# Seven experts' down projections with both weight parts in one 512-column product, and a reordered last layer norm

**Profiler page.** The page is one execution under the profiler, slowest core; times in us unless marked ns, Lnnn a source line. Parts: engine busy times, 40 slices in busy tenths (PEclk is TensorE's granted clock), DMA queues, the critical chain, the costliest instruction groups (busy, mean ns, idle before and its releaser), DMA issues.

```text
span 419.6 us, 9151 instructions
## 1 busy us (share of the span) xinstructions
PE 407.9 (97%) x3611; PEld 330.9 (79%) x3611; DVE 325.7 (78%) x608; ACT 239.7 (57%) x463; POOL 175.0 (42%) x106
## 2 busy tenths in 40 slices
PE   8999999999999999999999999999799999999997
PEld 7787767676678787776666766677699999999997
DVE  5589688888876888768997776557559899998883
ACT  5776464445545545454455766526477947767650
POOL 1566008888575666348887698206000000000000
PEclk9999999999999999999999999999989999999999
DMA  6962000000000000010003000797004626650000
GB/s 209 278 189 62 0 2 2 2 2 0 2 2 2 1 2 2 2 51 2 2 2 102 2 2 2 278 377 243 2 0 150 209 72 215 215 211 1 2 2 25
DMA packets 19737, 30.63 MB, mean 73 GB/s; under 512 B 2480, under 2 KB 16048, under 8 KB 19696
## 3 DMA queue, kind: packets, MB, share of 16 engines
q1 hardware_dynamic: 19616, 29.79, 21.3%
q0 software_dynamic: 80, 0.26, 0.2%
HBM read 29.79 MB, written 0.26 MB: 72 GB/s over the span
## 4 chain that ended last, share of the span: by engine, by line
PE 90%; DVE 4%; ACT 2%; POOL 1%; issue 1%; DVEq 0%; POOLq 0%
PE bank L1463 15%; PE bank L1448 12%; PE bank L1353 11%; PE bank L1330 7%; PE bank L1701 6%; PE bank L1702 6%; PE bank L1706 6%; PE bank L1363 4%; PE bank L1723 3%; PE bank L1724 3%; PE bank L1726 3%; PE bank L1557 2%; PE bank L1338 2%; ACT v L710 1%; PE bank L1280 1%
## 5 line engine op out<-in xcount | busy, mean ns | idle before, releaser
L963 DVE TENSOR_REDUCE mx<-bank 128x1 f32<-128x512 f32 (+1 forms) x144 | 87.5, 658 | 17.5 <-PE bank L1363 17.2
L1019 DVE TENSOR_TENSOR ering<-bank,mb 128x512 f32<-128x512 f32 (+1 forms) x128 | 79.4, 664 | 20.6 <-PE bank L1448 15.9
L761 ACT ACTIVATE ering<-ering 128x512 f32<-128x512 f32 (+1 forms) x128 | 74.3, 614 | 22.4 <-DVE ering L1019 22.3
L627 POOL TENSOR_TENSOR esum<-esum,ering 128x1024 f32<-128x1024 f32 (+1 forms) x32 | 74.4, 2325 | 15.4 <-ACT ering L761 12.8
L627 POOL TENSOR_TENSOR esum_odd<-esum_odd,ering 128x1024 f32<-128x1024 f32 (+1 forms) x26 | 61.1, 2350 | 24.2 <-ACT ering L761 22.7
L1463 PE MATMUL bank<-ering,v 128*64 128x256 f32 (+1 forms) x560 | 69.1, 386 | 0.0
L1448 PE MATMUL bank<-qh,ks 64*128 64x256 f32 (+1 forms) x560 | 63.5, 287 | 0.9 <-DVE ering L1019 0.8
L716 ACT ACTIVATE ks<-bank 128x512 fp32r<-128x512 f32 (+1 forms) x36 | 20.8, 576 | 67.3 <-PE bank L1353 67.1
L1448 PEld LDWEIGHTS bank<-qh,ks 64*128 64x128 f32 (+1 forms) x560 | 48.3, 184 | 9.3 <-issue 7.9
L1463 PEld LDWEIGHTS bank<-ering,v 128*64 128x64 f32 (+1 forms) x560 | 36.9, 136 | 23.3 <-issue 5.7
L1701 PE MATMUL bank<-xh,gu_l 128*128 128x256 f32 x180 | 48.2, 289 | 0.0
(11 more groups left out here) (230 smaller groups left out, 812.3 us busy)
## 6 DMA issues: line engine op xcount, KB each, us to landing
wgu<-exp_wgu SPq DMA_DIRECT2D x8, 1408.0 KB, 6.8
wd<-exp_wd SPq DMA_DIRECT2D x8, 640.0 KB, 7.3
wdt_s<-wdT SPq DMA_DIRECT2D x2, 1024.0 KB, 7.2
wgu<-base_wgu SPq DMA_DIRECT2D x1, 1408.0 KB, 6.6
raw<-ctxT SPq DMA_DIRECT2D x4, 256.0 KB, 3.5
raw<-ctxT SPq DMA_DIRECT2D x2, 512.0 KB, 5.4
wdk<-wdT SPq DMA_DIRECT2D x1, 1024.0 KB, 5.2
wd<-exp_wd SPq DMA_DIRECT2D x16, 64.0 KB, 7.1
```

Source lines behind the costliest of these rows:

```text
L627: pool.tensor_tensor(acc_e, acc_e, ering[n % RING][0:r, :, part, :], ALU.add).then_inc(summed, 1)
L761: act.activation(e, e, ACT.Exp, scale=XD ** -0.5).then_inc(e_ready, 1)
L963: dve.tensor_reduce(mx[:, k, c:c + 1], bank_at["look", p, c, k][:, 0:keys_of(c)], AX_X, ALU.max).then_inc(pr_max, 1)
L1019: dve.tensor_tensor(ering[u % RING][0:r, h, 0:n, :], bank_at["scores", u, h][0:r, 0:n * T].rearrange("p (n t) -> p n t", n=n), top_of, ALU ...
```

**Old kernel.**

| what | value |
|---|---|
| time, median of 2 runs | 420.57 us (420.53 to 420.61) |
| the profiled execution's own time | 422.17 us |
| its span in the trace | 419.6 us |
| TensorE (PE) busy | 407.9 us, 97% |
| PE weight loads (overlapping PE) | 330.9 us, 79% |
| VectorE (DVE) busy | 325.7 us, 78% |
| ScalarE (ACT) busy | 239.7 us, 57% |
| the chain that ended last | PE 90%, DVE 4%, ACT 2% |
| mean granted TensorE clock | 0.995 of full speed |

**Computes.**

```python
def _swiglu_mlp(x, wgu, wd, inter):
    gu = x @ wgu
    a = jax.nn.silu(gu[:, :inter]) * gu[:, inter:]
    return a @ wd
...
x = x + _L0_xattn_ref(_layernorm(x, axis=-1), ctx_768, ...)
x = x + _L0_attn_ref(_layernorm(x, axis=-1), ...)
# feed-forward, on xt = _layernorm(x):   H = 256, I = 704, E = 8, TOP_K = 2
base_y = _swiglu_mlp(xt, base_wgu, base_wd, I)
probs = jax.nn.softmax(xt @ gate_w, axis=-1)
topw, topi = jax.lax.top_k(probs, TOP_K)
topw = topw / jnp.sum(topw, axis=-1, keepdims=True)
cw = jnp.zeros((T, E), x.dtype).at[jnp.arange(T)[:, None], topi].add(topw)
out = base_y
for e in range(E):
    out = out + cw[:, e:e + 1] * _swiglu_mlp(xt, exp_wgu[e], exp_wd[e], I)
x = x + out
```

**Change tried.**

- Experts 1 to 7: the high and low parts of the down weights lie beside each other (`wd_hl`), and one product of 512 columns replaces the two of 256 with the same stationary operand. The high half and the low half arrive in one PSUM bank's two halves, are summed apart in `acc` (now with two halves of C) and are joined by `join_halves` before the last expert. Experts 0 and 8 keep products of 256 columns.
- A token tile of down now takes a whole bank: bank 6 + tt for every expert up to 7, and banks 0 and 1 for the last. Hence down(e) for e = 1 to 7 waits for `acc_ready` at TT * e, which is the sum of expert e - 1, where it waited for that of expert e - 2. The wait on `ng_ready` stands ahead of down(0) instead of down(1), since the router's logits lie in bank 7. The place of `add_expert` in VectorE's order stays.
- The last norm uses the helper `layernorm`: both tiles' sums and statistics first, then both normalisations.
- `normalise_heads` multiplies in one instruction instead of two, with `w_c` laid out to match; the number and place of the small filler products (`keep_busy`) about the last norm are others.

```diff
--- before.py
+++ after.py
@@ -268,7 +268,7 @@
             assert ffn[0] <= ident_at
             return at(name, shape, dt, ffn[0] - int(np.prod(shape[1:])) * 4)
 
-        gu_h, gu_l, gt_h, gt_l, wd_h, wd_l = [], [], [], [], [], []
+        gu_h, gu_l, gt_h, gt_l, wd_hl, wd_h, wd_l = [], [], [], [], [], [], []
         for i in range(2):
 
             gu_h.append(expert_buffer(f"gu_h{i}", [P, 2 * CC, IFULL * P]))
@@ -277,14 +277,15 @@
             gt_l.append(expert_buffer(f"gt_l{i}", [P, 2 * CC, ITAIL]))
             if i == 0:
                 assert ffn[0] <= s2_at + 24576
-            wd_h.append(expert_buffer(f"wd_h{i}", [P, ICH, C]))
-            wd_l.append(expert_buffer(f"wd_l{i}", [P, ICH, C]))
+            wd_hl.append(expert_buffer(f"wd_hl{i}", [P, ICH, 2, C]))
+            wd_h.append(wd_hl[i][:, :, 0, :])
+            wd_l.append(wd_hl[i][:, :, 1, :])
         hid_h = [expert_buffer(f"hid_h{i}", [P, ICH, T]) for i in range(2)]
         hid_l = [expert_buffer(f"hid_l{i}", [P, IFULL, T]) for i in range(2)]
         xh, xl = at("xh", [P, CC, T], F32R, ering_at), at("xl", [P, CC, T], F32R, ering_at + 2048)
         hid, sg = at("hid", [P, HID, T], F32, ering_at + 4096), at("sg", [P, HID, T], F32, ering_at + 4096 + HID * 1024)
-        acc = at("acc", [P, TT, C], F32, ering_at + 4096 + HID * 2048)
-        cw_at = ering_at + 4096 + HID * 2048 + 2048
+        acc = at("acc", [P, TT, 2, C], F32, ering_at + 4096 + HID * 2048)
+        cw_at = ering_at + 4096 + HID * 2048 + 4096
         assert cw_at + 640 <= mb_at
         lg = at("lg", [P, TT, 8], F32, cw_at)
         t8 = at("t8", [P, TT, 8], F32, cw_at + 64)
@@ -307,7 +308,7 @@
             "x_in", "wdt_in", "up_in", "qw_in", "cw_in", "kw_in", "vw_in", "misc_in"))
         raw_in = [sem(f"raw_in{i}") for i in range(len(RAW))]
         ffn_in = [sem(f"ffn_in{i}") for i in range(NSLOT)]
-        wc_in, beside_ready = sem("wc_in"), sem("beside_ready")
+        wc_in = sem("wc_in")
         wout_in = sem("wout_in")
         out_done, tab_in, gsel_ready = sem("out_done"), sem("tab_in"), sem("gsel_ready")
         const_ready, bd_zero, bd_ready = sem("const_ready"), sem("bd_zero"), sem("bd_ready")
@@ -488,7 +489,9 @@
 
         def Y(e, tt):
 
-            return bank[6 + (e + (tt if e == E else 0)) % 2][:, tt * C:(tt + 1) * C]
+            if e == E:
+                return bank[tt][:, 0:C]
+            return bank[6 + tt][:, 0:2 * C if e else C]
 
 
         def gate_up_pieces(e, main, tail):
@@ -574,7 +577,7 @@
                     sp.dma_start(wd[s][h * ITAIL:(h + 1) * ITAIL, IFULL, :], dn[IFULL * P:I, :]).then_inc(ffn_in[s], 16)
             for tt in range(TT):
                 sp.wait_ge(acc_ready, E * TT + tt + 1)
-                sp.dma_start(out[tt * P:(tt + 1) * P, :], acc[:, tt, :]).then_inc(out_done, 16)
+                sp.dma_start(out[tt * P:(tt + 1) * P, :], acc[:, tt, 0, :]).then_inc(out_done, 16)
             sp.wait_ge(out_done, 16 * TT)
 
         @block.gpsimd
@@ -1123,12 +1126,10 @@
                 dve.wait_ge(y2_done, i + 1)
                 link(dve.transpose(yt[:, qt, :, :].rearrange("p b j -> p (b j)"), bank[YB[qt]][:, :]))
                 link(dve.reciprocal(rdy[:, qt, :], yt[:, qt, :, AD]))
-                heads = yt[:, qt, :, 0:AD].rearrange("p (a b k) d -> p b a k d", a=2, b=2)
-                sums = rdy[:, qt, :].rearrange("p (a b k j) -> p b a k j", a=2, b=2, j=1).broadcast_to([P, 2, 2, 4, AD])
-                beside = yc[:, qt, :, :].rearrange("p (a k) (b d) -> p b a k d", a=2, b=2)
-                dve.tensor_tensor(beside[:, 0], heads[:, 0], sums[:, 0], ALU.mult).then_inc(beside_ready, 1)
-                link(dve.tensor_tensor(beside[:, 1], heads[:, 1], sums[:, 1], ALU.mult))
-                dve.wait_ge(beside_ready, i + 1)
+                heads = yt[:, qt, :, 0:AD].rearrange("p (b k) d -> p b k d", b=2)
+                sums = rdy[:, qt, :].rearrange("p (b k j) -> p b k j", b=2, j=1).broadcast_to([P, 2, 8, AD])
+                beside = yc[:, qt, :, :].rearrange("p k (b d) -> p b k d", b=2)
+                link(dve.tensor_tensor(beside, heads, sums, ALU.mult))
                 dve.transpose(y2[:, qt, :, :].rearrange("p g q -> p (g q)"), yc[:, qt, :, :].rearrange("p b j -> p (b j)")).then_inc(y2_ready, 1)
 
             rotary(1)
@@ -1152,15 +1153,7 @@
             normalise_heads(0)
             normalise_heads(1)
 
-            for i, tt in enumerate(tile_order(2)):
-                dve.wait_ge(o2_done, i + 1)
-                link(dve.tensor_tensor(xs[:, tt, :], bank[O2[tt]][:, 0:C], xs[:, tt, :], ALU.add))
-                link(dve.bn_stats(st[:, tt, :], xs[:, tt, :]))
-                dve.bn_aggr(ag[:, tt, :], st[:, tt, :]).then_inc(ln_ready, 1)
-                dve.wait_ge(sd_ready, TT * 2 + i + 1)
-                link(dve.reciprocal(rs[:, tt:tt + 1], sd[:, tt:tt + 1]))
-                dve.tensor_scalar(xn[:, tt, :], xs[:, tt, :], ag[:, tt, 0:1], rs[:, tt:tt + 1],
-                                  ALU.subtract, ALU.mult).then_inc(xn_ready, 1)
+            layernorm(2, xs, xn, added=(bank[O2[0]], bank[O2[1]]), added_done=o2_done)
             for i in range(TT):
                 dve.wait_ge(xh_ready, (1, len(TURNED))[i])
                 dve.tensor_tensor(turned_part(xl, i, 0, CC), turned_bank(i, 0, CC), turned_part(xh, i, 0, CC).bitcast(F32),
@@ -1229,12 +1222,26 @@
                     dve.wait_ge(acc_ready, TT * e)
                 for tt in range(TT):
                     dve.wait_ge(yd_done, TT * e + (tt + 1 if e == E else TT))
-                    y = Y(e, tt)
+                    y, first = Y(e, tt), acc[:, tt, 0, :]
                     if e == 0:
-                        dve.tensor_tensor(acc[:, tt, :], y, xs[:, tt, :], ALU.add).then_inc(acc_ready, 1)
+                        dve.tensor_tensor(first, y, xs[:, tt, :], ALU.add).then_inc(acc_ready, 1)
+                        continue
+                    weight = cw[:, tt, e - 1:e]
+                    if e == 1:
+                        link(dve.tensor_scalar(acc[:, tt, 1, :], y[:, C:2 * C], weight, None, ALU.mult))
+                    if e in (1, E):
+                        dve.scalar_tensor_tensor(out=first, in0=y[:, 0:C], scalar=weight, in1=first,
+                                                 op0=ALU.mult, op1=ALU.add).then_inc(acc_ready, 1)
                     else:
-                        dve.scalar_tensor_tensor(out=acc[:, tt, :], in0=y, scalar=cw[:, tt, e - 1:e],
-                                                 in1=acc[:, tt, :], op0=ALU.mult, op1=ALU.add).then_inc(acc_ready, 1)
+                        both = acc[:, tt, :, :].rearrange("p j c -> p (j c)")
+                        dve.scalar_tensor_tensor(out=both, in0=y, scalar=weight, in1=both,
+                                                 op0=ALU.mult, op1=ALU.add).then_inc(acc_ready, 1)
+
+            def join_halves():
+
+                dve.wait_ge(acc_ready, TT * E)
+                for tt in range(TT):
+                    link(dve.tensor_tensor(acc[:, tt, 0, :], acc[:, tt, 0, :], acc[:, tt, 1, :], ALU.add))
 
             for e in range(E + 1):
                 for i in range(ICH):
@@ -1254,6 +1261,7 @@
                         router_weights()
             hidden_lo((E + 1) * ICH - 1)
             add_expert(E - 1)
+            join_halves()
             add_expert(E)
 
 
@@ -1662,6 +1670,7 @@
             outputs2(2)
             pe.wait_ge(wc_in, 16)
             for i, tt in enumerate(tile_order(2)):
+                keep_busy(bank[2], (10, 5)[i])
                 pe.wait_ge(y2_ready, i + 1)
                 for g in range(AG // 2):
                     ins = mm(bank[O2[tt]][:, 0:C], y2[:, tt, g, :], wc[:, g, :], start=(g == 0), stop=(g == AG // 2 - 1))
@@ -1669,12 +1678,12 @@
 
 
             for i, tt in enumerate(tile_order(2)):
-                keep_busy(bank[1], (3, 10)[i])
+                keep_busy(bank[2], (16, 2)[i])
                 pe.wait_ge(xn_ready, TT * 2 + i + 1)
                 for ct in range(CC):
                     ins = pe.transpose(XT[i][:, ct * P:(ct + 1) * P], xn[:, tt, ct * P:(ct + 1) * P], ident[:, :])
                 ins.then_inc(xt_done, 1)
-            keep_busy(bank[1], 5)
+            keep_busy(bank[2], 5)
 
             def gate_up(e):
                 for i in range(ICH):
@@ -1707,23 +1716,27 @@
                     ins.then_inc(gu_done, 1)
 
             def down(e):
-                if e >= 2:
-                    pe.wait_ge(acc_ready, TT * (e - 1))
+                if 1 <= e < E:
+                    pe.wait_ge(acc_ready, TT * e)
                 pe.wait_ge(wdh, e + 1)
                 pe.wait_ge(wdl, e + 1)
                 for tt in range(TT):
-                    if e == E and tt:
-                        pe.wait_ge(acc_ready, TT * E)
+                    if e == E:
+                        pe.wait_ge(prod_ready, E * ICH + tt + 1)
                     o = Y(e, tt)
                     q = slice(tt * P, (tt + 1) * P)
```

(14 more changed lines are left out.)

**Effect.** Change in run time: +5.5%.

| kernel | time, median | range | ratio to before, 95% interval |
|---|---|---|---|
| before | 420.57 us (2 runs) | 420.53 to 420.61 | |
| changed | 444.58 us (2 runs) | 444.28 to 444.88 | 1.0554, 1.0528 to 1.058 |

What follows compares the result with a forecast made beforehand. TensorE was taken to set the experts' time. Waits of 17 us, less 1 for products, 0.7 for norm and head and up to 2 for clock, were written as +14 (near 434.5); 2.5 for lowered clock gave 437 us, range 430 to 448.

Steps and rivals of the forecast that it cites:

- the moved wait: Experts' stage: down(e) needs expert e - 1's sum, left in chunk 3 of expert e + 1; waits 17 us.
- The single waits: TensorE: 3 us at down(0), 4.4 after gate_up(2), 2.2 + 4 x 1.9 = 10 for down(2) to down(6).
- The cycle: Down(2) to down(6): sum, down, next gate_up's first chunk, Silu, VectorE to the next sum; 13.8 us instead of 12.0.
- The wider sums: VectorE's part of the cycle: 0.5 us added to 7.1 for sums twice as wide.
- The clock: TensorE after the new idle times: they may lower the clock; 2.5 us added.
- The front: Before the experts: shorter norm and head step gain 0.7 us; moved fillers may return up to 2 us of clock.
- The wide products: Experts' down projections: 84 merged pairs gain about 0.01 us each, 1 us in all; same columns streamed.
- The way to end not slower: VectorE, needing 10.5 us an expert, catches up after two waits: 424.5 us; within 2% was given 0.07.

**Why the prediction was right in kind and short in size.**

- **The cause was as foreseen.** The prediction followed the moved wait: a down projection now needs the sum of the expert just before, which VectorE still issues in chunk 3 of the expert after next. It put slower by over 2% at 0.90, 437 us in a range of 430 to 448; the kernel took 444.58, up from 420.57. The kernel before with nothing but the moved waits took 440.2 us beside 420.84 for the kernel before in the same series. With only the sums moved from chunk 3 to chunk 0, the changed kernel took 423.73. The main cause is this wait for a late sum; the profile shows it as 14.9 us of TensorE idle in six waits, and 3.0 us more for the router's value.
- **The single waits.** Predicted were 3, 4.4, 2.2 and four times 1.9 us, 17.2 together. The idle time in the trace is 2.96, 4.46, 2.49 and four times 1.98, 17.8 together. By the starts of the products it is 18.9 us: each wait also costs about 0.15 us in which the last product before it counts as busy while no new one starts. Of the 18.9 us 3.1 are due to the sums of double width: with the moved waits but narrow products and sums it was 15.8.
- **The cycle was mis-sized by 0.3 us.** The loop sum, down projection, first chunk of the next gate_up, VectorE up to the next sum was given 13.8 us in the prediction and took 14.1 (14.09 from down(3) to down(4)). VectorE's part was read off a stretch of the kernel before in which VectorE lagged and found ScalarE's weights ready. Once VectorE starts fresh, its low part of the next weights waits 0.38 us for ScalarE's high part. The wider sums took what was given: two of 256 columns 0.87 us, two of 512 columns 1.41 us. The median single one went from 0.477 to 0.747 us. The Trainium skill, "VectorE: DVE Perf Modes", the section on the TRN2 errata, has (N + 151)/0.96 ns for float32 tensor_tensor, hence an estimated 0.267 us for 256 columns more. The two medians agree with this slope (0.270 us), though the operation here is scalar_tensor_tensor with an operand in PSUM.
- **The clock was the term most in error.** The prediction added 2.5 us for clocks lowered by the new idle time; the profiled execution lost 5.7 us in three of the seven down projections that begin with a wait, and filling the waits with small products took 5.8 us off the time (438.8 us). The clock was 1.00 ahead of the waits, TensorE then idled, and the granted clock fell to 0.50 in these three; with fillers in the same waits it was 1.00. The Trainium skill, "TensorE: Matmul & The Clock Gate", section "What's actually happening", says the array is throttled by default and that activity releases it; the pair of traces agrees.
- **The front was over-sized.** 0.7 us for shorter steps and up to 2 us for the clock were predicted. The edits about the last norm and the head step alone, in the kernel before, returned 0.9 us (419.96 beside 420.84). The clock's part was read from one traced execution of 422.17 us, in which the first gate_up took 9.47 us instead of 8.07; but nine of 13 executions took 420.7 to 420.9 us, five of them with a mean clock of 1.000.
- **The wide products were no win to speak of.** About 0.01 us for each of 84 pairs was assumed, 1 us. A down projection that starts without a wait took 4.00 us (430.81 to 434.81) where it took 4.08, so seven of them save 0.6 us. The columns streamed are the same.
- **The sum.** 18.9 us of waits + 5.7 of low clock - 0.9 at the front - 0.6 of products = 23.1 us; measured were 24.0 between the medians. Between the two traced executions (422.17 and 444.28 us) it is 22.1; the front gave 2.3 us there, 1.4 of it by the clock of the first gate_up, and the terms add up to 21.7. The rest, 0.9 and 0.4 us, is not explained. The forecast of 437 us lay 7.6 us below the measured time, and waits, clock, front and products all missed on that side. Its own terms, 17 us of waits less 1, 0.7 and 2, give 13.3 us where it wrote 14, so by them it was 436.4 us.
- **The way to end not slower did not come about.** In it VectorE catches up so that the sums come in time, at 424.5 us. VectorE did catch up, and even stood idle for 2.9 us in each cycle. That does not help: the engine is idle because the first chunk of the next gate_up stands behind the waiting down projection. Spare throughput cannot shorten a loop that goes through both engines in turn. A time near it, 423.73 us, was reached only by moving the sums forward.

**What to carry to other kernels.**

When a change makes an accumulator bank serve every iteration instead of every second one, write down the loop that closes: here sum, product, next product's first chunk, then VectorE's order up to the next sum. Its length, not the busy share of either engine, is the new period. A cheap repair can be the place of the freeing instruction in its own engine's order: one line took the time from 444.58 to 423.73 us. That undid the loss without making the change a gain, since the kernel before took 420.84 in the same series. The Trainium skill, "Perfetto Trace Analysis", section "Optimization Strategy", says that the same gap repeating on the engine that should be saturated can mean too few SBUF or PSUM buffers; the four waits of 1.98 us here are that pattern, and show that an order can be mended where there is no bank to spare.

**What the runs showed of the hardware.**

- A wait of 1.98 us ahead of down(4) was followed by a granted clock of 0.56 from 390 to 392 us, and an equal wait ahead of down(3) by 1.00. In one execution of the changed kernel with its sums moved forward, a wait of 2.96 us was followed by 1.00 as well. The same idle time may or may not lower the clock, so this cost differs between executions: the times of that kernel ran from 422.58 to 425.13 us, with mean clocks of 0.999 to 0.992.
- At a granted clock of 1.00 a product of 512 columns followed by one of 256 took 0.35 us from start to start of the next wide one (375.40 to 375.75), at 0.50 0.64 us (344.43 to 345.07).
